# Grouping the products with V in a two-layer transformer kernel: two key tiles every second step

## The chip, the cores and the metric

The kernel runs on one core of a Trainium2 chip. The metric is the device time of one launch in microseconds; the kernel before has a median of 1705.26 us over three runs (1704.53 to 1706.09). Engine names in the profile: PE is TensorE, PEld its weight loads, DVE VectorE, ACT ScalarE, POOL GpSimd, SP the queue that issues DMAs.

## The reference

Two layers, each of attention and a mixture of experts, on x of 8 batches x 512 tokens x 128 features, all in float32. The change lies in the attention of layer 1, which works on the normalised x:

```python
cp = leaky_relu(einsum('btd,cd->btc', x, Wc) + bc)
q, k = cp[..., :128], cp[..., 128:256]     # 16 heads of 8
v = cp[..., 256:]                          # 16 heads of 64
scores = einsum('bqhd,bkhd->bhqk', q, k) / sqrt(8)
attn = softmax(scores)
out = einsum('bhqk,bkhd->bqhd', attn, v)
x = x + (x + leaky_relu(einsum('btv,dv->btd', out, Wo) + bo))
```

There is no causal mask in this layer: every query block of 512 meets all four key tiles of 128.

## The kernel before, in words

`attention1` writes out, for each engine by hand, one instruction stream over the same grid: `time` (the turn of a batch, -2 to 8), `p` (one of 8 pairs of heads) and `v` (one of 4 key tiles). One (time, p, v) is called a step; a turn has 32 of them. Engines meet by semaphores alone, and each engine takes its stream strictly in the order written.

In a step TensorE does the following, in this order:

- `scores(s, v)`, L1131 to L1139: two matmuls in bfloat16, one for each head of the pair, on rows 0 to 63 and 64 to 127 of the array. They write the two halves of the one scores tile `S`. Each half waits (`exp_done`) until ScalarE has taken the exponential of that half of the step before.
- `maxima(m, pair, v)`, L1141 to L1151: two matmuls for the row maxima of a head pair four pairs ahead, into one of two `WORK` banks, which VectorE reduces (L932).
- extra work, `aux(name, b)` or `project(...)`, in the steps that the table `AUX` names: projections to values (VA, VB), queries and keys (Q, K), transposes of x (XT) and of the maxima (MT), column sums of the probabilities (SUM), the output projection (PJA, PJB) and its transpose (PTR). All of it goes through one PSUM bank, `AX1`. The next user waits (`aux_free`) until VectorE or ScalarE has emptied it.
- `values(n)`, L1153 to L1165: the product with V of the step two before, in float32, one matmul for each head on columns 0 to 63 and 64 to 127 of the array. The four key tiles of a head pair accumulate in the one bank `O`. The first of the four waits (`ou_done`) until ScalarE has copied the last pair's result out. A float32 matmul stands in the profile as two passes, so a call of `values` is four rows.

ScalarE's stream in a step (L1104 on): in v = 2 `keep`, the copy of the last head pair's `O` (L1050, it waits for `pv_done` of all four key tiles); then `exponent` (L1041), which writes the probabilities of the step into one of six `PT` buffers and so waits for `pv_done` of six steps before; then its share of emptying `AX1` (L1060 for MT, L1069 for Q and K, L1075 and L1078 for the output projection). VectorE's stream: `reduce` of the step (L932), the leaky step of the values of the step before (L949), and its share of emptying `AX1` (L942 values, L954 Q and K, L971 XT, L977 SUM). GpSimd adds up probabilities by pairs of key tiles (L876), multiplies with the reciprocals (L884) and splits numbers into bfloat16 parts (L851, L855).

The table of extra work, by (p, v): even steps have SUM3 (0,2), MT1 (1,0), SUM0 (2,2), PJB (3,2), SUM1 (4,2), XT (5,0), Q (5,2), K (6,0), SUM2 (6,2) and the first half of PJA (7,2); odd steps have VB0 (0,3), VB1 (1,1), VB2 (1,3), VB3 (2,1), MT2 (2,3), the first half of PJB (3,1), PTR (4,1), MT3 (4,3), VA0 (5,1), VA1 (5,3), VA2 (6,1), MT0 (6,3), VA3 (7,1) and the second half of PJA (7,3).

Of the kernel before, what the change touches and what calls it, by code (L numbers as in the profile page):

```python
# [15 lines left out]
TT = T // P  # L16
NT = B * TT
HEADS = 16
PAIRS = HEADS // 2
# [582 lines left out]
def attention1(nc, ctx, X, MV, RSTD, C, w, scratch, ffn_out):  # L602
# [6 lines left out]
    SLOTS = B * PAIRS  # L609
    GROUPS = SLOTS // 2  # L610
    RING = 6

    buffers = ExitStack()

    def sb(name, shape, dt=F32):
        return buffers.enter_context(nc.sbuf_tensor(L + name, shape, dt))
# [13 lines left out]
    def aux_at(time, p, v):  # L630
        return [(n, time + off) for (pp, vv, n, off) in AUX if (pp, vv) == (p, v) and 0 <= time + off < B]
# [14 lines left out]
    def slot_at(time, p):  # L646
        s = PAIRS * time + p
        return s if 0 <= s < SLOTS else None

    def max_pair(time, p):  # L650
        return slot_at(time, p + 4) if p < 4 else slot_at(time + 1, p - 4)
# [5 lines left out]
    with buffers:  # L657
# [10 lines left out]
        MT = sb("max_rows", [2 * PARTS, 2, 2, T], BF16)  # L668
        PT = sb("probs", [P, RING, 2, T])
        PS = sb("prob_sums", [P, 3, 2, 2, T])  # L670
# [67 lines left out]
        with nc.Block() as block:  # L738
# [107 lines left out]
            def _(pool):  # L846
# [23 lines left out]
                def add_keys(s, c):  # L870
                    n = TT * s + 2 * c
                    if c == 0 and s >= 3:
                        g = (s - 3) // 2
                        pool.wait_ge(aux_full, aux_turn[(f"SUM{g % 4}", g // 4)] + 1)
                    pool.wait_ge(exp_done, 2 * (n + 2))
                    pool.tensor_tensor(PS[:, s % 3, c], PT[:, n % RING], PT[:, n % RING + 1], ALU.add)\  # L876
                        .then_inc(ps_done, 1)
# [154 lines left out]
            def _(act):  # L1032
                def exponent(s, v):
                    n = TT * s + v
                    if n >= RING:
                        old = n - RING
                        act.wait_ge(pv_done, old + 1)
                        act.wait_ge(ps_done, old // 2 + 1)
                    for half in range(2):
                        act.wait_ge(s_full, 2 * n + half + 1)  # L1040
                        act.activation(PT[:, n % RING, half, :], S[:, half, :], ACT.Exp,  # L1041
                                       scale=scale).then_inc(exp_done, 1)
# [85 lines left out]
            def _(pe):  # L1128
                def scores(s, v):
                    n = TT * s + v  # L1130
                    b, p = divmod(s, PAIRS)  # L1131
                    if v == 0 and p % 2 == 0:
                        pe.wait_ge(m_loaded, MROWS * (s // 2 + 1))
                    for half in range(2):
                        r = 64 * half
                        if n >= 1:
                            pe.wait_ge(exp_done, 2 * (n - 1) + half + 1)
                        pe.matmul(S[:, half, :], KA[r:r + KZ, b % 2, p, v * P:(v + 1) * P],  # L1138
                                  QA[r:r + KZ, b % 2, p, :], start=True, stop=True).then_inc(s_full, 1)  # L1139

                def maxima(m, pair, v):  # L1141
                    b, p = divmod(pair, PAIRS)
                    if m >= 2:
                        pe.wait_ge(w_free, m - 1)
                    if p == 0 and v == 0:
                        pe.wait_ge(stacked, STACKED * (b + 1))
                    for half in range(2):
                        r = 64 * half
                        i = pe.matmul(WORK[:, m % 2, half, :], QA[r:r + KQ, b % 2, p, v * P:(v + 1) * P],  # L1149
                                      KA[r:r + KQ, b % 2, p, :], start=True, stop=True)  # L1150
                    i.then_inc(w_full, 1)  # L1151

                def values(n):  # L1153
                    s, kt = divmod(n, TT)
                    b, p = divmod(s, PAIRS)
                    if kt == 0 and s >= 1:
                        pe.wait_ge(ou_done, s)
                    if p % 4 == 0:
                        pe.wait_ge(leaky, leaky_turn[(f"V{'AB'[p // 4]}{kt}", b)] + 1)
                    pe.wait_ge(exp_done, 2 * n + 2)  # L1160
                    for half in range(2):
                        at = DV * (2 * p + half)
                        i = pe.matmul(O[DV * half:DV * half + DV, :], V[:, kt, at:at + DV], PT[:, n % RING, half, :],  # L1163
                                      start=(kt == 0), stop=(kt == TT - 1))
                    i.then_inc(pv_done, 1)  # L1165

                def project(b, chunks, name):
                    if b == 0 and chunks[0] == 0:
                        pe.wait_ge(weights, LANDED)
                    for c in chunks:  # L1170
                        pe.wait_ge(norm_done, PAIRS * b + c + 1)
                        i = pe.matmul(AX1[:, :], WO[:, c, :], CT[:, c, :], start=(c % 4 == 0), stop=(c == 3))
                    if chunks[-1] == 7:
                        i = pe.matmul(AX1[:, :], identf[:, :], PA[:, :], start=False, stop=True)
                    if chunks[-1] % 4 == 3:
                        i.then_inc(aux_full, 1)
# [47 lines left out]
                for time in TIMES:  # L1224
                    for p in range(PAIRS):
                        for v in range(TT):
                            s, pair = slot_at(time, p), max_pair(time, p)
                            if s is not None:
                                scores(s, v)
                            if pair is not None:  # L1230
                                maxima(m, pair, v)
                                m += 1
                            if (p, v) == (3, 1) and 0 <= time - 1 < B:
                                pe.wait_ge(aux_free, aux_turn[("PJB", time - 1)])
                                project(time - 1, (4, 5), "PJB")
                            if (p, v) == (7, 2) and 0 <= time < B:
                                pe.wait_ge(aux_free, aux_turn[("PJA", time)])
                                project(time, (0, 1), "PJA")
                            for name, b in aux_at(time, p, v):
                                aux(name, b)  # L1240
                            n = TT * (PAIRS * time + p) + v - 2
                            if 0 <= n < TT * SLOTS:
                                values(n)


E = 8
# [545 lines left out]
def program(nc, a, out):  # L1792
    with ExitStack() as ctx:
# [33 lines left out]
        def rstd(tag):  # L1827
            step = sem(f"{tag}_rstd_step")
            rooted = sem(f"{tag}_rooted")
            with nc.Block() as block:  # L1830
# [17 lines left out]
                def _(act):  # L1848
# [6 lines left out]
        moe(nc, ctx, 0, X, MV, RSTD, C, {k[7:]: v for k, v in a.items() if k.startswith("L0_ffn")},  # L1855
            xbuf[0], ybuf[0])
        attention1(nc, ctx, X, MV, RSTD, C,
                   {k[8:]: v for k, v in a.items() if k.startswith("L1_attn")}, scratch[1],
                   ybuf[0][0:B * T].rearrange("(t p) d -> p t d", p=P))
# [40 lines left out]
```

## Time and profile before

| | us |
|---|---|
| median of three runs | 1705.26 |
| the profiled execution | 1696.6 |
| its span in the trace | 1694.8 |
| TensorE busy (matmuls) | 1301.0, 77% of the span |
| VectorE busy | 900.9, 53% |
| ScalarE busy | 775.1, 46% |
| GpSimd busy | 807.7, 48% |
| first scores of layer 1 to the last | 701.55 to 1329.53 |

Busy times overlap, so their shares do not add up. A timeline row is one instruction or a run of like ones: its start and length in us, the engine, the line, the operation, what it writes and reads, the count, and in brackets how long the engine stood idle before it and what released it. A row's length covers the pipeline behind a matmul too, so successive rows of TensorE overlap by some 0.07 to 0.17 us; what a group costs is the distance from its start to the next row's start.

### The profile page before, as it was taken

What the parts mean: (1) busy time and instruction counts of PE and PEld (TensorE: products, weight loads), DVE (VectorE), ACT (ScalarE), POOL (GpSimd) and SP (SyncE); (2) the same over time, 40 slices, a digit from 0 to 9 for tenths busy, and PEclk for the clock granted to TensorE, in tenths of its full rate; (3) what the DMA queues carried; (4) which work ended last, traced back from release to release, by engine and by line L of the source; (5) the groups of instructions that cost most, each with busy time, mean ns of one, the idle gap of its engine ahead of it and who ended that gap; (6) DMA issues with size and microseconds to landing.
All of it is one profiled execution on the core that took longest, in us unless ns stands there. A gap on an engine that the chain in (4) does not pass through costs nothing. (4 is left out here: it accounts for less than half of the span.)

```text
span 1694.8 us, 24631 instructions
## 1 busy us (share of the span) xinstructions
PE 1301.0 (77%) x8202; PEld 592.8 (35%) x8202; DVE 900.9 (53%) x1562; ACT 775.1 (46%) x1507; POOL 807.7 (48%) x861
## 2 busy tenths in 40 slices
PE   3798898897409931899999999999999740079991
PEld 1344444443408830222222222222222240068881
DVE  3667777772502215777777777867775051022223
ACT  1476767774204421365666565666556210033330
POOL 4233333331063421367676666767666406734441
PEclk9999999997559975699999999999999855589996
DMA  4233333310055742213131314141311104137765
GB/s 109 58 97 96 96 95 92 91 37 1 9 138 148 201 130 58 50 34 80 30 84 27 83 28 86 39 81 46 64 28 28 39 1 128 50 110 202 204 185 160
DMA packets 144571, 140.85 MB, mean 83 GB/s; under 512 B 24112, under 2 KB 118768, under 8 KB 141392
## 3 DMA queue, kind: packets, MB, share of 16 engines
q1 hardware_dynamic: 125216, 118.79, 28.8%
q0 software_dynamic: 7104, 14.66, 2.5%
q10 hardware_dynamic: 12144, 6.03, 1.3%
q8 instruction: 60, 0.98, 0.2%
q14 instruction: 47, 0.39, 0.1%
HBM read 98.17 MB, written 40.47 MB: 82 GB/s over the span
## 5 line engine op out<-in xcount | busy, mean ns | idle before, releaser
L876 POOL TENSOR_TENSOR A_prob_sums<-A_probs 128x1024 f32<-128x1024 f32 x128 | 302.5, 2364 | 185.1 <-ACT A_probs L1041 159.9
L932 DVE TENSOR_REDUCE A_neg_max<-A_work 128x2 f32<-128x1024 f32 x256 | 312.2, 1222 | 124.1 <-PE A_work L1149 123.0
L1041 ACT ACTIVATE A_probs<-A_scores 128x512 f32<-128x512 f32 x512 | 277.7, 596 | 178.4 <-PE A_scores L1138 174.3
L1163 PE MATMUL A_o<-A_probs,A_v 128*64 128x512 f32 x1024 | 276.6, 619 | 2.4 <-ACT A_ctxT L1050 2.4
L1673 ACT ACTIVATE F_hT<-F_hp,F_w 128x256 f32<-128x256 f32 x252 | 105.2, 470 | 300.3 <-PE F_hp L1641 298.8
L422 ACT ACTIVATE A_probs<-A_scores 128x512 f32<-128x512 f32 (+1 forms) x384 | 179.5, 521 | 74.2 <-PE A_scores L497 74.1
L1733 POOL DMA_INDIRECT results<-F_ys,F_xs x126 | 121.2, 962 | 163.5 <-DVE F_ys L1696 143.5
L1630 PE MATMUL F_tp<-identf,F_xs 128*128 128x128 f32 x126 | 26.3, 296 | 174.2 <-DMA F_xs<-x_slots 174.1
L1149 PE MATMUL A_work<-k_stack,q_stack 48*128 48x512 bf16 x512 | 106.0, 394 | 36.0 <-DMA k_stack<-qk_scratch 31.1
L1641 PE MATMUL F_hp<-F_xsT,F_w 128*128 128x256 f32 x504 | 123.4, 389 | 0.2
L1651 PEld LDWEIGHTS F_yp<-F_w,F_hT 128*128 128x128 f32 x1008 | 122.1, 192 | 3.1
L1651 PE MATMUL F_yp<-F_w,F_hT 128*128 128x128 f32 x1008 | 122.4, 275 | 0.0
L333 DVE TENSOR_REDUCE A_neg_max<-A_work 128x8 f32<-128x1024 f32 x64 | 78.5, 1226 | 82.4 <-PE A_work L515 82.4
L1690 DVE TENSOR_TENSOR F_y_biased<-F_yp,F_b 128x256 f32<-128x256 f32 x63 | 26.8, 425 | 166.0 <-PE F_yp L1651 166.0
L1684 DVE COPY F_xsT<-F_tp 128x256 f32<-128x256 f32 x63 | 26.5, 421 | 154.2 <-PE F_tp L1630 153.2
L1138 PE MATMUL A_scores<-q_stack,k_stack 64*128 64x512 bf16 x512 | 107.4, 388 | 0.0
L1723 POOL DMA_INDIRECT x_slots<-F_xn,F_slot x96 | 92.5, 964 | 29.6 <-issue 28.4
L497 PE MATMUL A_scores<-q_stack,k_stack 64*128 64x512 bf16 (+3 forms) x512 | 96.3, 314 | 13.0 <-ACT A_probs L422 7.8
L1138 PEld LDWEIGHTS A_scores<-q_stack,k_stack 64*128 64x128 bf16 x512 | 29.4, 93 | 208.9 <-issue 111.4
L1163 PEld LDWEIGHTS A_o<-A_probs,A_v 128*64 128x64 f32 x1024 | 50.9, 135 | 143.6 <-issue 89.5
L297 POOL TENSOR_SCALAR_AFFINE_SELECT A_probs<-A_probs 128x256 f32<-128x256 f32 x64 | 26.0, 406 | 150.5 <-ACT A_probs L422 150.5
L1641 PEld LDWEIGHTS F_hp<-F_xsT,F_w 128*128 128x128 f32 x504 | 93.2, 195 | 11.9 <-DVE F_xsT L1684 1.0
(211 smaller groups left out, 1976.2 us busy)
## 6 DMA issues: line engine op xcount, KB each, us to landing
A_recip<-A_recips SPq DMA_DIRECT2D x64, 256.0 KB, 4.0
F_w<-in_L_ffn_w SPq DMA_DIRECT2D x63, 258.0 KB
F_w<-in_L_ffn_w SPq DMA_DIRECT2D x63, 256.0 KB
qk_scratch<-A_qk_parts SPq DMA_DIRECT2D x64, 192.0 KB, 3.1
k_stack<-qk_scratch SPq DMA_DIRECT2D x192, 64.0 KB
x_slots<-zero SPq DMA_DIRECT2D x16, 520.0 KB, 3.8
F_xs<-x_slots SPq DMA_DIRECT2D x63, 130.0 KB
q_stack<-qk_scratch SPq DMA_DIRECT2D x32, 192.0 KB
```

The lines of the kernel that those rows point to most:

```text
L422: act.activation(PT[:, s % 4, half, at:at + width], S[:, half, 0:width], ACT.Exp, scale=scale).then_inc(exp_done, 1)
L497: i = pe.matmul(S[:, half, at:at + T - kt * P], KA[r:r + KZ, b % 2, p, kt * P:(kt + 1) * P], QA[r:r + KZ, b % 2, p, kt * P:T], start=True, ...
L876: pool.tensor_tensor(PS[:, s % 3, c], PT[:, n % RING], PT[:, n % RING + 1], ALU.add)\
L932: dve.tensor_reduce(M[:, g % 2, v, 2 * i:2 * i + 2], WORK[:, m % 2], AX.X, ALU.max, negate=True).then_inc(w_free, 1)
L1041: act.activation(PT[:, n % RING, half, :], S[:, half, :], ACT.Exp, scale=scale).then_inc(exp_done, 1)
L1138: pe.matmul(S[:, half, :], KA[r:r + KZ, b % 2, p, v * P:(v + 1) * P], QA[r:r + KZ, b % 2, p, :], start=True, stop=True).then_inc(s_full, 1)
L1149: i = pe.matmul(WORK[:, m % 2, half, :], QA[r:r + KQ, b % 2, p, v * P:(v + 1) * P], KA[r:r + KQ, b % 2, p, :], start=True, stop=True)
L1163: i = pe.matmul(O[DV * half:DV * half + DV, :], V[:, kt, at:at + DV], PT[:, n % RING, half, :], start=(kt == 0), stop=(kt == TT - 1))
L1641: i = pe.matmul(HP[:, 2 * u + half, a * TS:(a + 1) * TS], W1[:, m, c * P:(c + 1) * P], XST[:, u, :], start=True, stop=True)
L1651: i = pe.matmul(YP[:, u, s * P:(s + 1) * P], HT[:, u, c, s * P:(s + 1) * P], W2[:, m, c, :], start=(c == 0), stop=(c == HC - 1))
L1673: act.activation(HT[:, u, c, :], HP[:, 2 * u + c // 2, (c % 2) * TS:(c % 2 + 1) * TS], func, bias=W1[:, m, H + c:H + c + 1]).then_inc(h_do ...
L1733: pool.indirect_dma_start(ybuf, bass.IndirectOffsetOnAxis(ap=XS[:, m, c, D:D + 1].bitcast(U32), axis=0), YS[:, u, c, :], None).then_inc(y_ ...
```

## The change

In layer 1's attention, `values` is called for no key tile in the even steps (v = 0 and 2), and for two key tiles, one behind the other, in the odd steps (v = 1 and 3): there, behind the step's scores, maxima and extra work, the key tiles of three and two steps before.

```diff
+    BURST = 2
...
-                            n = TT * (PAIRS * time + p) + v - 2
-                            if 0 <= n < TT * SLOTS:
-                                values(n)
+                            if v % BURST == 1:
+                                last = TT * (PAIRS * time + p) + v - 2
+                                for n in range(last - BURST + 1, last + 1):
+                                    if 0 <= n < TT * SLOTS:
+                                        values(n)
```

The streams of the other engines stay as they were. On TensorE, at the start of a turn (p = 0, v = 0 to 2 of turn 1), this stood before; A_scores is `scores`, A_work `maxima`, A_o `values`, A_aux extra work:

```order
L1138 MATMUL A_scores<-q_stack,k_stack 128x512 x2
L1149 MATMUL A_work<-k_stack,q_stack 128x512 x2
L1163 MATMUL A_o<-A_probs,A_v 64x512 x2
L1138 MATMUL A_scores<-q_stack,k_stack 128x512 x2
L1149 MATMUL A_work<-k_stack,q_stack 128x512 x2
L1163 MATMUL A_o<-A_probs,A_v 64x512 x2
L1138 MATMUL A_scores<-q_stack,k_stack 128x512 x2
L1149 MATMUL A_work<-k_stack,q_stack 128x512 x2
L1215 MATMUL A_aux<-A_prob_sums,A_ones 32x512 x8
L1163 MATMUL A_o<-A_probs,A_v 64x512 x2
```

At the same place there now stands (all lines are one further down):

```order
L1139 MATMUL A_scores<-q_stack,k_stack 128x512 x2
L1150 MATMUL A_work<-k_stack,q_stack 128x512 x2
L1139 MATMUL A_scores<-q_stack,k_stack 128x512 x2
L1150 MATMUL A_work<-k_stack,q_stack 128x512 x2
L1164 MATMUL A_o<-A_probs,A_v 64x512 x4
L1139 MATMUL A_scores<-q_stack,k_stack 128x512 x2
L1150 MATMUL A_work<-k_stack,q_stack 128x512 x2
L1216 MATMUL A_aux<-A_prob_sums,A_ones 32x512 x8
L1139 MATMUL A_scores<-q_stack,k_stack 128x512 x2
L1150 MATMUL A_work<-k_stack,q_stack 128x512 x2
```

In the first two steps, which have no extra work, the second step's scores now follow the first step's maxima directly, and four matmuls of `values` stand together; the sums are now followed by scores.

The second place is p = 5, v = 2 and 3 to p = 6, v = 0 of turn 0, with the projections to queries (first L1202 row), to values (L1208) and to keys (second L1202 row). Before:

```order
L1138 MATMUL A_scores<-q_stack,k_stack 128x512 x2
L1149 MATMUL A_work<-k_stack,q_stack 128x512 x2
L1202 MATMUL A_aux<-A_xT,A_w_c 128x512
L1163 MATMUL A_o<-A_probs,A_v 64x512 x2
L1138 MATMUL A_scores<-q_stack,k_stack 128x512 x2
L1149 MATMUL A_work<-k_stack,q_stack 128x512 x2
L1208 MATMUL A_aux<-A_w_c,A_xT 128x512
L1163 MATMUL A_o<-A_probs,A_v 64x512 x2
L1138 MATMUL A_scores<-q_stack,k_stack 128x512 x2
L1149 MATMUL A_work<-k_stack,q_stack 128x512 x2
L1202 MATMUL A_aux<-A_xT,A_w_c 128x512
```

Now:

```order
L1139 MATMUL A_scores<-q_stack,k_stack 128x512 x2
L1150 MATMUL A_work<-k_stack,q_stack 128x512 x2
L1203 MATMUL A_aux<-A_xT,A_w_c 128x512
L1139 MATMUL A_scores<-q_stack,k_stack 128x512 x2
L1150 MATMUL A_work<-k_stack,q_stack 128x512 x2
L1209 MATMUL A_aux<-A_w_c,A_xT 128x512
L1164 MATMUL A_o<-A_probs,A_v 64x512 x4
L1139 MATMUL A_scores<-q_stack,k_stack 128x512 x2
L1150 MATMUL A_work<-k_stack,q_stack 128x512 x2
L1203 MATMUL A_aux<-A_xT,A_w_c 128x512
```

Between the two users of the bank `AX1`, the query and the value projection, there now stand only the scores and the maxima of one step.

## Rows read from the trace of the kernel before

**Rows 1.** The page: granted clock by slice, and the products with V.

```profile
PEclk9999999997559975699999999999999855589996
...
L1163 PE MATMUL A_o<-A_probs,A_v 128*64 128x512 f32 x1024 | 276.6, 619 | 2.4 <-ACT A_ctxT L1050 2.4
```

**Rows 2.** Busy time by engine in one stretch (PE, PEld, DVE, ACT, POOL; clock; DMA).

```profile
1064.00:1136.00 72.00, 71.63 (x364) 18.21 (x362) 55.47 (x65) 43.17 (x78) 53.07 (x40) 1.00 0.28 57
```

**Rows 3.** TensorE's timeline, turn 5 from its start, and turn 6's first row.

```profile
1103.04 0.39 PE L1138 MATMUL A_scores<-q_stack,k_stack 64*128 64x512 bf16 x2
...
1103.58 1.08 PE L1163 MATMUL A_o<-A_probs,A_v 128*64 128x512 f32 x4
1104.59 0.48 PE L1138 MATMUL A_scores<-q_stack,k_stack 64*128 64x512 bf16 x2
...
1105.22 1.08 PE L1163 MATMUL A_o<-A_probs,A_v 128*64 128x512 f32 x4
1106.23 0.39 PE L1138 MATMUL A_scores<-q_stack,k_stack 64*128 64x512 bf16 x2
...
1110.17 1.12 PE L1208 MATMUL A_aux<-A_w_c,A_xT 128*128 128x512 f32 x2
...
1112.24 0.39 PE L1138 MATMUL A_scores<-q_stack,k_stack 64*128 64x512 bf16 x2
...
1114.87 1.12 PE L1208 MATMUL A_aux<-A_w_c,A_xT 128*128 128x512 f32 x2
...
1183.72 0.39 PE L1138 MATMUL A_scores<-q_stack,k_stack 64*128 64x512 bf16 x2
```

**Rows 4.** ScalarE's timeline beside it: exponentials, and a copy of maxima.

```profile
1103.55 1.09 ACT L1041 ACTIVATE A_probs<-A_scores 128x512 f32<-128x512 f32 x2 [0.72 <-PE A_scores L1138]
...
1113.71 1.00 ACT L1060 ACTIVATE A_max_rows<-A_aux 6x1024 bf16<-6x1024 bf16 x1
```

**Rows 5.** TensorE's timeline, two successive scores in turn 7, without maxima.

```profile
1309.13 0.39 PE L1138 MATMUL A_scores<-q_stack,k_stack 64*128 64x512 bf16 x2
...
1310.46 0.70 PE L1138 MATMUL A_scores<-q_stack,k_stack 64*128 64x512 bf16 x2
```

**Rows 6.** TensorE's timeline, the end of the stage: three products with V together.

```profile
1331.77 2.79 PE L1163 MATMUL A_o<-A_probs,A_v 128*64 128x512 f32 x12
1334.49 1.92 PE L1215 MATMUL A_aux<-A_prob_sums,A_ones 128*32 128x512 f32 x16
```

**Rows 7.** Timelines of VectorE and TensorE, turn 5: who empties the aux bank.

```profile
1106.88 1.23 DVE L932 TENSOR_REDUCE A_neg_max<-A_work 128x2 f32<-128x1024 f32 x1 [0.33 <-PE A_work L1149]
1108.76 0.69 DVE L977 COPY A_sums<-A_aux 128x512 f32<-128x512 f32 x1 [0.65 <-PE A_aux L1215]
...
1156.44 0.39 PE L1138 MATMUL A_scores<-q_stack,k_stack 64*128 64x512 bf16 x2
...
1159.67 1.12 PE L1208 MATMUL A_aux<-A_w_c,A_xT 128*128 128x512 f32 x2
...
1158.86 0.75 DVE L954 SCALAR_TENSOR_TENSOR A_qk<-A_aux,A_b_qk,A_qk 128x512 f32<-128x512 f32 x1
...
1167.06 0.39 PE L1138 MATMUL A_scores<-q_stack,k_stack 64*128 64x512 bf16 x2
...
1168.85 1.37 DVE L949 SCALAR_TENSOR_TENSOR A_v<-A_v 128x512 f32<-128x512 f32 x1
1170.15 0.68 DVE L977 COPY A_sums<-A_aux 128x512 f32<-128x512 f32 x1
```

**Rows 8.** TensorE's timeline, turn 5: the step with the transpose of x, and VA0.

```profile
1151.48 0.39 PE L1138 MATMUL A_scores<-q_stack,k_stack 64*128 64x512 bf16 x2
...
1154.37 1.12 PE L1208 MATMUL A_aux<-A_w_c,A_xT 128*128 128x512 f32 x2 [0.15 <-DVE A_xT L971]
```

**Rows 9.** Layer 0: busy times of one stretch, and TensorE's timeline at its beginning.

```profile
84.00:88.00 4.00, 4.00 (x32) 1.78 (x31) 2.46 (x6) 3.04 (x6) 1.20 (x5) 0.57 0.01 2
...
83.63 0.68 PE L574 MATMUL A_aux<-identf,A_o_raw 128*128 128x128 f32 x4 [1.09 <-DVE A_qk_rest L358]
```

## The prediction

> **What bounds the kernel now.** I read the page first for the stage, then the windows for its limit, then TensorE's, ScalarE's and VectorE's timelines side by side. The page's clock row is at or near full speed through layer 1's attention (slices 18 to 31 of 40), and one row shows the 1024 matmul passes of the products with V, "O" from here on [rows 1]. In the window of 72 us TensorE is busy for 71.63 us at a granted clock of 1.00; VectorE, ScalarE and GpSimd stand at 55, 43 and 53 us [rows 2]. So this stage is TensorE's, and whatever makes TensorE stand still there is paid in full.
>
> One turn of a batch is 32 steps, 16 pairs of an even step a and an odd step a+1. Turn 5 begins at 1103.04 and turn 6 at 1183.72: 80.68 us [rows 3]. Inside a step the group behind the maxima starts 0.54 after the scores (1103.04 to 1103.58), and an O occupies 1.01 up to the next scores (1103.58 to 1104.59) [rows 3].
>
> The wait that matters is hidden at present. There is one scores tile per half, so the scores of step n+1 wait until ScalarE has taken the exponentials of step n, half by half. The exponentials of the scores of 1103.04 start at 1103.55 and both are done at 1104.64 [rows 4]: 1.60 after the scores began. The next scores began at 1104.59, and their row is 0.48 long instead of 0.39 [rows 3]: the second half came 0.09 late, at 1104.69, some 0.05 behind the exponential. So **scores to scores takes at least 1.65 us**, and the O between them (with 0.54 ahead of it) fills 1.55 of that. Where steps lack the maxima's product the same shows: 1309.13 to 1310.46 is 1.33, and the second row is 0.70 long, 0.31 more than 0.39; its second half started 1.64 after the first scores [rows 5].
>
> **What the change does to a pair.** Only TensorE's order changes; instructions, operands and DMAs are the same in number. The O of the even step goes behind the odd step's maxima and extra work, and two O stand together. Everything on the other engines keeps its order. The queue behind the moved O is the next scores, which wait on exponentials, not on O. ScalarE's copy of O waits for the fourth O of a head pair, in the odd step as before, and a probability buffer is needed again only six steps later: nothing new waits there.
>
> *The gain.* Between O and scores TensorE takes 1.01; three O in a row at the stage's end take 1331.77 to 1334.49, 2.72, so two at 0.86 and one at 1.00 [rows 6]. Two together cost 0.86 + 1.01 = 1.87; **one change between kinds of product, 0.15, is saved in a pair**.
>
> *The loss.* Take a pair from its scores on; let s be the time at which the group behind the odd step's maxima begins. Before, the pair is s + (extra work) + 1.01 long; after, s' + (extra work) + 1.87. So a pair changes by **0.86 + (s' - s)**: the moved O has to be paid in full, unless its removal lets the odd step begin earlier. It could begin up to 1.01 earlier. What holds it:
>
> - *Even step without extra work: 6 pairs of 16.* The exponentials hold it: s' = 1.65 + 0.53 = 2.18; s was 1105.22 - 1103.04 = 2.18 [rows 3]. Change +0.86 each, 5.2 in all.
> - *Query and key projections: 2 pairs.* The odd step's values product needs the same aux bank, which ScalarE and then VectorE empty: s was 1156.44 to 1159.67, 3.23, because VectorE's last reading of the bank, begun at 1158.86, held it [rows 7]. That chain begins with the scores, not with O, so s' is 3.23 too. +0.86 each, 1.7.
> - *Sums of probabilities: 4 pairs.* s was 1106.23 to 1110.17, 3.94 [rows 3]. VectorE's copy out of the bank runs from 1108.76 for 0.69 [rows 7]: 3.22 after the scores, and the bank's next user can start some 0.07 later, at s' = 3.29. +0.21 each for three of them, 0.6. In the fourth a leaky step of 1.37 beside GpSimd's work delays the copy to 1170.15, plus 0.68, which is 3.77 after its scores at 1167.06 [rows 7]; behind GpSimd's long subtraction I expect it again, s' about 3.9, +0.8.
> - *Row maxima: 1 pair.* s was 1112.24 to 1114.87, 2.63 [rows 3]. ScalarE's copy runs from 1113.71 for 1.00 [rows 4], so s' is 2.47 + 0.07 = 2.54. +0.8.
> - *Transpose of x: 1 pair.* Before, 1151.48 to 1154.37 is 2.89 [rows 8]. The copy stands behind a reduction of 1.23, begun 0.65 after the scores [rows 7], and takes 0.68, so s' is 0.65 + 1.23 + 0.68 + 0.05 = 2.6. +0.5.
> - *Output projections: 2 pairs.* The even part is 1.9 long or more, nothing is emptied in between: s' = s - 1.01, and the pair gains 0.15 each, -0.3.
>
> Sum of a turn: 5.2 + 1.7 + 0.6 + 0.8 + 0.8 + 0.5 - 0.3 = 9.3 us. Eight turns give 74.4. The first pair has no O (-0.9); turn 0 lacks two of the covered pairs (+1.7) and has three already held by ScalarE (-1); turns 6 and 7 swap some classes for one another, within 0.5 in sum. I take **+74 us**.
>
> The profiled execution took 1696.6 us (span 1694.8), 8.7 below the median of 1705.3. The added stall is a count of waits, so I add it to the median: **1779 us**.
>
> *Not shown before.* No row has extra work directly followed by scores, since an O always stood between. I priced that change like extra work to O. From below it is that, from above it adds the 0.15 of O to scores; only the pairs that nothing else holds feel it, 2 x 8 x 0.15 = 2.4 us. The second unknown is how early the aux bank is free. From below, it never holds a pair: ten pairs gain 0.15, and a turn is 5.2 - 1.5 = 3.7, 29 us in all, 1734. From above, it holds every pair that empties the bank as long as before: 14 x 0.86 - 0.3 = 11.7 a turn, 94 us, 1799. I stand between, nearest the copies' rows.
>
> **The rivals.**
> *The bank holds all pairs:* 1799 as above. For it speaks that VectorE has 55 of 72 us in hand work and takes reductions in order; against it that the pace falls by a tenth, which gives VectorE slack. Own range 1790 to 1805.
> *The extra work covers fully:* 1734. For it speaks that the sums' rows leave 0.65 idle ahead of the copy [rows 7]; against it that query, key and maxima are held by chains that begin with the scores.
> *Faster:* the wait for the exponentials is not what starts the odd scores, and only the saved change counts: 128 pairs x 0.15 = 19 us, 1686. It decides where less than 0.15 a pair stays uncovered. Against it: a row that came late by 0.09 with a whole O in between [rows 3]. The Trainium skill, "TensorEngine Tiling (Array Packing)", section Key Properties, says that changing the tiling mode drains TensorE; by that rule alone the change would give these 19 us. The trace agrees on the 0.15 and not on the sum, as the wait is the larger.
> *The clock falls:* TensorE now idles about 0.6 us and again 0.4 in many pairs. In layer 0 a stretch with a gap of 1.09 us ahead of the transposes was followed by a granted clock of 0.57 for 4 us [rows 9]. Once in each of 48 pairs without extra work that is 48 x 4 x 0.43 = 83 us more, 1862. Against it: most of these gaps are shorter; only those behind a held bank, about 1.0 in the query and key pairs, come near. The Trainium skill, "TensorE: Matmul & The Clock Gate", section What's actually happening, makes the throttled clock the default that only activity releases; by it this rival is real, and no row here has this pattern of gaps.
> *No effect:* the order above moves 128 O for certain, so this needs two equal errors.
>
> **How the numbers follow.** Forecast 0.66, own range 1767 to 1791 (0.1 either way on each of 15 pairs a turn). Bank holds all 0.14, covers fully 0.09, faster 0.03, clock 0.07, none 0.01. The forecast and the first rival make 0.80, so the range goes from 1755, where the fourth sum and half of the held chains are covered after all, to 1802, the upper bound with the 2.4. A measurement here tells 0.2%, some 3.4 us, from no change: faster 0.03, within 0.01, slower 0.96.
>
> **What would show it.** A turn of about 90 us instead of 80.68; the four O passes of a product in groups of eight lasting about 1.9; TensorE idle ahead of the odd scores for some 0.5 us, released by ScalarE's exponentials, six times a turn, and ahead of the odd extra work, released by VectorE or ScalarE, eight times; TensorE's busy time unchanged or a little less; the granted clock still 1.00 there; layer 0 and both expert layers as before. I am wrong if the odd scores start 0.6 after the even ones, if the turn differs by less than 4 us, if clock falls appear in the stage, or if time moves outside it.

## The result, and the profile after

The changed kernel's median is 1773.46 us over four runs (1770.66 to 1775.92) beside 1704.89 for the kernel before: a ratio of 1.0409, 95% interval 1.0371 to 1.0447. It is slower by 68.6 us by the medians. The profiled execution took 1770.66 us, with a span of 1768.9 against 1694.8.

The page of the changed kernel, the same rows as [rows 1] and TensorE's busy time:

```profile
PE 1306.8 (74%) x8170; PEld 608.5 (34%) x8202; DVE 883.3 (50%) x1562; ACT 774.2 (44%) x1507; POOL 797.5 (45%) x861
...
PEclk9999999996569955999999999999999965579996
```

The work is the same; TensorE's 1301.0 us are now 1306.8 in a longer span. Below, one turn by the windows view, and then the whole stage from the first scores to the last (PE, PEld, DVE, ACT, POOL; clock; DMA):

```profile
1151.21:1241.43 90.22, 81.37 (x402) 22.68 (x400) 57.67 (x69) 49.22 (x90) 54.87 (x43) 1.00 0.23 52
...
705.20:1403.40 698.20, 627.51 (x3070) 173.36 (x3068) 429.17 (x513) 378.56 (x690) 422.66 (x323) 1.00 0.22 49
```

A turn is 90.22 us where it was 80.68, and TensorE stands idle for 8.85 of it; in [rows 2] it stood idle for 0.37 of 72. The clock is 1.00 throughout, the higher of its two levels (2.4 GHz). The stage is 698.2 us long, before 628.0 (from 701.55 to 1329.53): +70.2 of the span's 74.1. Of the rest, 3.65 lies before the first scores, in code that did not change; over the runs of this study the first scores came anywhere from 697.4 to 710.3.

TensorE's timeline at the start of turn 5, which answers to [rows 3]:

```profile
1151.20 0.39 PE L1139 MATMUL A_scores<-q_stack,k_stack 64*128 64x512 bf16 x2
1151.43 0.38 PE L1150 MATMUL A_work<-k_stack,q_stack 48*128 48x512 bf16 x2
1152.36 0.88 PE L1139 MATMUL A_scores<-q_stack,k_stack 64*128 64x512 bf16 x2 [0.55 <-ACT A_probs L1042]
1152.85 0.60 PE L1150 MATMUL A_work<-k_stack,q_stack 48*128 48x512 bf16 x2
1153.38 1.94 PE L1164 MATMUL A_o<-A_probs,A_v 128*64 128x512 f32 x8
1155.25 0.39 PE L1139 MATMUL A_scores<-q_stack,k_stack 64*128 64x512 bf16 x2
```

The odd scores come 1.16 us after the even ones, released by ScalarE's exponentials. Their row is 0.88 long, 0.49 more than usual, since the second half waits on: 1.16 + 0.49 = 1.65 from scores to scores. The two products start 2.18 after the pair's first scores, as before (1103.04 to 1105.22), and take 1.87 instead of 1.01. That is the whole loss of such a pair: 4.05 instead of 3.19.

The pairs with query and key projections, and VectorE beside them:

```profile
1210.59 0.39 PE L1139 MATMUL A_scores<-q_stack,k_stack 64*128 64x512 bf16 x2
...
1213.82 1.13 PE L1209 MATMUL A_aux<-A_w_c,A_xT 128*128 128x512 f32 x2 [0.88 <-DVE A_qk L955]
1214.87 1.94 PE L1164 MATMUL A_o<-A_probs,A_v 128*64 128x512 f32 x8
...
1217.28 1.12 PE L1203 MATMUL A_aux<-A_xT,A_w_c 128*128 128x512 f32 x2
1218.34 0.44 PE L1139 MATMUL A_scores<-q_stack,k_stack 64*128 64x512 bf16 x2
```

Here the odd step's value projection waits 0.88 for VectorE's reading of the aux bank and starts 3.23 after the scores, the 3.23 of before [rows 7]. The last two rows hold the price that no row of before had shown: extra work directly followed by scores takes 1.06, as much as extra work followed by a product with V.

The change by pairs, in us against the same pair before (distance between the scores rows of successive even steps; turns 1, 2, 4 and 5 agree within 0.01; sums 0 to 3 are the steps SUM0 to SUM3, in head pairs 2, 4, 6 and 0):

| pairs of a turn | forecast | measured |
|---|---|---|
| 6 without even extra work | +0.86 each | +0.86 four times, +0.82, +0.85 |
| query, key | +0.86 each | +0.86 each |
| sums 3, 0, 1 | +0.21 each | +0.19 each |
| sums 2, the forecast's fourth | +0.8 | +1.13 |
| maxima | +0.8 | +0.76 |
| transpose of x | +0.5 | +0.56 |
| output projection, 2 | -0.15 each | -0.15 each |
| turn | +9.3 | +9.54 |

### The profile page after: what moved, and what is told of

Its sections match the earlier page's. It is cut to its first block and busy times, and to the rows that moved or that the text cites. A ratio compares the mean times of both kernels' runs of the same rounds, so it can differ in the third digit from the quotient of the medians.

```text
span 1768.9 us, 24599 instructions
## 1 busy us (share of the span) xinstructions
PE 1306.8 (74%) x8170; PEld 608.5 (34%) x8202; DVE 883.3 (50%) x1562; ACT 774.2 (44%) x1507; POOL 797.5 (45%) x861
## 5 line engine op out<-in xcount | busy, mean ns | idle before, releaser
L1164 PE MATMUL A_o<-A_probs,A_v 128*64 128x512 f32 x1024 | 247.7, 605 | 0.0
L1139 PE MATMUL A_scores<-q_stack,k_stack 64*128 64x512 bf16 x512 | 128.6, 388 | 39.4 <-ACT A_probs L1042 32.3
L1150 PE MATMUL A_work<-k_stack,q_stack 48*128 48x512 bf16 x512 | 115.9, 393 | 33.2 <-DMA k_stack<-qk_scratch 28.4
L1164 PEld LDWEIGHTS A_o<-A_probs,A_v 128*64 128x64 f32 x1024 | 62.2, 136 | 143.5 <-issue 118.5
```

## The experiments

**Which pairs pay.** The theory: a pair pays 0.86 for the moved product, less what its odd step begins earlier. The rival: two products in a row cost more by themselves, alike in every pair. Two runs split the change between the pairs without even extra work and the others (the second has `not in` for `in`):

```diff
+last = TT * (PAIRS * time + p) + v - 2
+if (p, v // 2) in ((0, 0), (1, 1), (2, 0), (3, 0), (4, 0), (7, 0)):
+    due = (last - 1, last) if v % 2 else ()
+else:
+    due = (last,)
+for n in due:
+    values(n)
```

> Two products with V together only in the 6 pairs of a turn whose even step has no extra work; the other 10 pairs as before the change. My theory (each pair pays 0.86 us for the moved product, less what the odd step begins earlier; here the wait for the exponentials lets it begin no earlier): these 6 pairs gain 0.83 to 0.86 us each, the other 10 stay within 0.05, a turn is about 80.7 + 5.1 = 85.8 us, the time about 41 us over the kernel before. Rival (two products behind one another cost more by themselves, about the same in every pair, 9.5 / 16 = 0.6 us): 3.6 us a turn, 28 us in all.

> The complement: two products together only in the 10 pairs whose even step has extra work. My theory: query and key pairs +0.86 each, sums +0.2 three times and +1.1 once, maxima +0.76, transpose +0.56, output projection -0.15 twice; a turn about 80.7 + 4.4 = 85.1 us, the time about 35 us over the kernel before, and with the first experiment's it adds up to the whole change. Rival (about 0.6 us in every pair): 6 us a turn, 47 us in all, and the output projection's pairs longer, not shorter.

The first took 1.0199 of the time before (1.0153 to 1.0245), the second 1.0180 (1.0136 to 1.0224). In the first the six pairs paid +0.82 to +0.86 and the others 0.00, and two of its turns were 85.79 and 85.80: as the theory said. Other turns were 87.7 to 88.0, because in head pair 2 the idle pair paid +1.09 and the sums beside it, which had not been touched, +1.70. In the second every pair but one paid what it pays in the full change, to 0.01; the sums of head pair 2 paid +0.75 instead of +0.19, so that a turn was 85.67 and not 85.1. No pair paid 0.6 for grouping alone, and the output projections' pairs got shorter. The rival falls by the pairs. The times alone would not have decided: the first run lay 34.5 us over the kernel before by the medians (41 by the theory, 28 by the rival), the second 33.3 (35 and 47). That these two add up to 67.8 beside the whole change's 68.6 is partly luck, as in the traces the two stages are 42.8 and 37.7 us longer, beside 70.2, since head pair 2 paid more in each. What the neighbours did in head pair 2 was not forecast; its cause is taken up below.

**Without the wait for the exponentials.** Two kernels take most of the exponentials away (a single instruction for 32 columns of each half), one of them with the order before, the other with the change:

```diff
-for half in range(2):
-    act.wait_ge(s_full, 2 * n + half + 1)
-    act.activation(PT[:, n % RING, half, :], S[:, half, :], ACT.Exp, scale=scale).then_inc(exp_done, 1)
+act.wait_ge(s_full, 2 * n + 2)
+act.activation(PT[:, n % RING, :, 0:32], S[:, :, 0:32], ACT.Exp, scale=scale).then_inc(exp_done, 2)
```

> The kernel before, but ScalarE takes the exponential of 32 of the 512 query columns of each half, in one instruction for both halves; the other columns of the probabilities stay at 1. So the exponentials are left out for the most part. It is the base for the next run. Both theories: TensorE was the bound anyway, a turn is 80.0 to 80.7 us.

> The change with the same short exponentials (most of them left out). My theory: scores to scores now takes about 1.05 us instead of 1.65, so in the 6 pairs without even extra work the odd step begins about 0.5 earlier than in the last run, and these pairs pay +0.3 to +0.4 instead of +0.86; the pairs held by the aux bank stay (query, key +0.86; maxima +0.5). A turn is 6 to 6.5 us longer than in the last run, where the change itself cost 9.5. Rival (two products together cost more by themselves): still 9.5.

The base took 1.0050 of the time before (0.9998 to 1.0101), the change with short exponentials 1.0224 (1.0173 to 1.0274, two runs). The base's usual turn was 81.16 and not 80.0 to 80.7: its sums 2 paid +1.13 there. Its turns 3, 4 and 6 were longer than that, with head pair 2 late, so turns 1, 2 and 5 are compared. TensorE's timeline of the change with short exponentials, at the start of turn 5:

```profile
1128.97 0.39 PE L1141 MATMUL A_scores<-q_stack,k_stack 64*128 64x512 bf16 x2
...
1129.79 0.39 PE L1141 MATMUL A_scores<-q_stack,k_stack 64*128 64x512 bf16 x2 [0.21 <-ACT A_probs L1044]
...
1130.32 1.94 PE L1166 MATMUL A_o<-A_probs,A_v 128*64 128x512 f32 x8
```

Scores to scores is 0.82 here, the products start 1.35 after the first scores, and the pair pays +0.13 against its base, less than the 0.3 to 0.4 expected, as the short exponential was shorter than I took it to be. Four of the six idle pairs paid +0.12 or +0.13, one -0.04, and the one of head pair 2 +0.83. Query and key still paid +0.86, the maxima +0.48, as forecast. A turn grew from 81.16 to 86.32, by 5.2 instead of 9.5; 6 to 6.5 were expected. The sums of head pair 2 (+1.88) and head pair 6 (-0.87, against the base's +1.13) moved beside it, as VectorE's work fell elsewhere. So the wait for the exponentials is what these pairs pay for, head pair 2 apart, where two leaky steps of 2.4 us beside GpSimd's additions make VectorE late.

**The aux bank.** The next run puts the two products ahead of the odd extra work:

```diff
+if v % BURST == 1:
+    last = TT * (PAIRS * time + p) + v - 2
+    for n in range(last - BURST + 1, last + 1):
+        if 0 <= n < TT * SLOTS:
+            values(n)
 if (p, v) == (3, 1) and 0 <= time - 1 < B:
...
 for name, b in aux_at(time, p, v):
     aux(name, b)
-if v % BURST == 1:
...
```

> As the change, but in the odd step the two products stand ahead of the extra work, not behind it. My theory (in 8 pairs the odd extra work waits for the one aux bank, and the two products can pass that time): the 6 pairs without even extra work stay at +0.86 against before; query and key pairs turn from +0.86 to between -0.2 and +0.1, the sums to between -0.15 and +0.1, maxima to about +0.4, transpose to about +0.2; a turn about 80.7 + 5 = 86 us, some 40 us over the kernel before instead of 69. Rival (the bank does not hold these pairs, two products cost more by themselves): a turn stays at about 90 us.

It took 1.0358 (1.0300 to 1.0416), 60 us over the kernel before by the medians instead of 40. Most held pairs turned as the theory said: sums -0.15 or +0.16, key +0.05, maxima +0.41, query +0.08 in most turns (+0.26 and +0.74 in two). The transpose's pair did not: it paid +0.63, where +0.2 was expected. And a turn was 88.3 to 90.2, not 86, which I had missed: the extra work now stands directly ahead of the next pair's scores, and its emptying on ScalarE ahead of their exponentials. ScalarE's and TensorE's rows at the pair behind the maxima of head pair 6:

```profile
1217.88 0.39 PE L1139 MATMUL A_scores<-q_stack,k_stack 64*128 64x512 bf16 x2
...
1219.52 0.86 PE L1139 MATMUL A_scores<-q_stack,k_stack 64*128 64x512 bf16 x2 [1.04 <-ACT A_probs L1042]
...
1217.98 1.01 ACT L1061 ACTIVATE A_max_rows<-A_aux 6x1024 bf16<-6x1024 bf16 x1 [1.46 <-PE A_aux L1192]
1218.90 1.05 ACT L1042 ACTIVATE A_probs<-A_scores 128x512 f32<-128x512 f32 x2
```

The scores of 1217.88 get their exponentials at 1218.90, 1.02 later instead of the usual 0.51, behind the copy of maxima. This pair and the one behind the maxima of head pair 2 paid +1.34 instead of +0.86. Once, in turn 1, the latter paid 2.99; that was not followed further.

**The fourth sums.** In the change these rows of VectorE, GpSimd and TensorE stand together (scores at 1222.92):

```profile
1224.72 1.76 DVE L950 SCALAR_TENSOR_TENSOR A_v<-A_v 128x512 f32<-128x512 f32 x1
1226.40 0.68 DVE L978 COPY A_sums<-A_aux 128x512 f32<-128x512 f32 x1
...
1223.79 2.14 POOL L852 TENSOR_TENSOR A_qk<-A_qk,A_qk_parts 128x1024 f32<-128x1024 f32 x1
...
1227.14 0.61 PE L1192 MATMUL A_aux<-identb,A_max_parts 128*6 128x128 bf16 x8 [1.21 <-DVE A_sums L978]
```

The leaky step takes 1.76 us, against 0.68 elsewhere, and ends 0.55 after GpSimd's subtraction. The next run lets VectorE empty the bank first:

```diff
+for name, b in aux_at(time, p, v):
+    evacuate(name, b)
 for name, b in aux_at(*step_before(time, p, v)):
     if name[0] == "V":
         leaky_values(name, b)
-for name, b in aux_at(time, p, v):
-    evacuate(name, b)
```

> As the change, but on VectorE the emptying of the aux bank stands ahead of the leaky step of the values of the step before. My theory for the pair of the fourth sums (its row maxima wait because the leaky step, slowed beside GpSimd's subtraction, stands ahead of the copy): that pair falls from +1.13 us against before to about +0.2, the query and key pairs by 0.1 at most; a turn about 89.2 us instead of 90.2, some 7 us less than the change in all. Rival (the sums themselves or the copy come late): no difference.

It took 1.0338 (1.0289 to 1.0388); a turn was 89.26, and the pair fell from +1.13 to +0.19. The query pair stayed at +0.86, the key pair went to +0.83. So the order on VectorE was the cause.

**Filling the wait.** The next run moves extra work into the even steps and groups everywhere (shown are the entries of the table that move and the condition for the first half of PJB):

```diff
-(1, 3, "VB2", 0), (2, 1, "VB3", 0), (4, 1, "PTR", -1), (7, 1, "VA3", 1)
+(1, 2, "VB2", 0), (2, 0, "VB3", 0), (4, 0, "PTR", -1), (7, 0, "VA3", 1)
-if (p, v) == (3, 1) and 0 <= time - 1 < B:
+if (p, v) == (3, 0) and 0 <= time - 1 < B:
```

> As the change, but five pieces of extra work are moved from the odd to the even step of their pair: VB2, VB3, the first half of PJB, PTR and VA3. My theory: they then fill the wait for the exponentials. Pairs with VB3, VA3 and PJB: from +0.86 against before to -0.2, unless the aux bank is not free yet for VB2 and VB3, whose predecessors stand closer (then up to +0.9 in these two); PTR +0.1. A turn between 85.3 and 88 us, the time 35 to 55 us over the kernel before. Rival (the wait for the exponentials is not what the 6 pairs pay): a turn stays at 90 us.

It took 1.0260 (1.0229 to 1.0290), 46 us over the kernel before by the medians, with turns of 86.5 to 87.5. The pairs with VB3, VA3 and the output projection went from +0.86 to -0.20, -0.20 and -0.25; VB2's to +0.15 to +0.32 and PTR's to +0.26, and the sums of head pair 2 behind them to +0.90. Where something fills the wait between the scores and the bank is free, the two products gain.

**Grouping only where it pays.** Head pairs 3 and 7 alone, with VA3 and the first half of PJB in the even step, and a control for the order on VectorE:

```diff
+if (p == 3 and time >= 1) or (p == 7 and (time < 7 or v > 1)):
+    due = (last - 1, last) if v % 2 else ()
+else:
+    due = (last,)
```

> The kernel before with products grouped by two only in head pairs 3 and 7 of a turn, where extra work covers the wait: VA3 and the first half of PJB are moved to the even step (in turn 0 pair 3, and in turn 7 the first half of pair 7, stay as before, as they have no extra work), and VectorE empties the aux bank ahead of the leaky step. My theory: these four half pairs change by -0.25, -0.15, -0.20 and -0.15 us, the others by 0.05 at most; a turn is 79.9 instead of 80.7 us, the time some 6 us (0.3 per cent) under the kernel before. Rival (grouping never gains): no turn under 80.6.

> The kernel before with VectorE emptying the aux bank ahead of the leaky step, and nothing else: the control for the last run. My theory: a product stands between the two users of the bank, so a turn changes by less than 0.3 us either way.

In turns 1 to 6 the four half pairs changed by -0.25, -0.15, -0.20 and -0.15, and undisturbed turns were 79.89. Yet the time was 1.0037 (1.0010 to 1.0063) of before, where 6 us less had been expected; the control's was 1.0023 (1.0000 to 1.0046), with turns of 80.65. Three turns were 84.1 to 85.8, the control had one of 86.6 and one of 83.1, and the kernel before one of 83.1. VectorE in the first of the long turns:

```profile
876.91 0.25 DVE L962 RECIPROCAL A_recip_fold<-A_sums_fold 128x16 f32<-128x16 f32 x1 [2.88 <-DMA A_sums_fold<-A_sums]
...
878.76 1.98 DVE L950 SCALAR_TENSOR_TENSOR A_v<-A_v 128x512 f32<-128x512 f32 x1
...
883.52 2.49 DVE L950 SCALAR_TENSOR_TENSOR A_v<-A_v 128x512 f32<-128x512 f32 x1
```

VectorE stands at the reciprocals until the fourth sums are back from memory: 10.0, 10.2 and 9.8 us after they were copied out of the bank in the three long turns, 8.4 to 8.6 in the others. Late by that, its leaky steps meet GpSimd's additions and take 1.8 to 2.6 us. Most of this way is a wait in SP's list, which goes in order. SP in the same turn, with the sums' store, the loads of the maxima and the load that brings the sums back:

```profile
867.38 0.57 SPq L782 DMA_DIRECT2D A_sums<-A_sums  x1
872.20 1.47 SPq L757 DMA_DIRECT2D q_stack<-A_max_rows  x2
875.35 0.35 SPq L790 DMA_DIRECT2D A_sums_fold<-A_sums  x1
```

The load goes out 7.97 us behind the store and lands after 1.55; in an undisturbed turn of the kernel before it goes out some 6.8 behind the store and lands after 1.6 to 1.8. In the second long turn it goes out in time and needs 3.27 to land; in the third it goes out 0.55 late and needs 2.41. A long landing has a companion in the traces: of 448 such loads in the fourteen traces, the 386 beside which no packet of an instruction queue moved (q8 and q14 on the page) landed in 1.49 to 1.85 us, and the 40 that took longer, 1.86 to 3.70, all had such a packet of 8 or 16 KB beside them. No run took these packets away, so they are a likely cause and not a shown one.

The last pair of runs takes the reciprocals one step later, with and without grouping:

```diff
-if v == 1 and group_after(s, 3) is not None:
+if v == 2 and group_after(s, 3) is not None:
     reciprocals(group_after(s, 3))
```

> Products grouped by two only in head pairs 3 and 7 as two runs ago, without the swap on VectorE, and VectorE takes the reciprocals of the sums one step later (v = 2, not 1). My theory: the four half pairs again change by -0.25, -0.15, -0.20 and -0.15 us; the turns of 84 to 86 us in that run came from VectorE standing at the reciprocals of the fourth sums when their round trip through memory took 10 us instead of 8.5; one step later it stands there less or not at all, so disturbed turns cost under 2 us more than the others. A turn is 79.8 to 80 us, the time 6 to 10 us under the kernel before (0.4 to 0.6 per cent). Rival (something else lengthens those turns): some turns are still 83 us or more, and the time is not under the kernel before.

> The kernel before with the reciprocals one step later, and nothing else: the control. My theory: a turn is 80.5 to 80.7 us with no turn over 82, the time 0 to 4 us under the kernel before. Rival: as there, one or two turns of 83 us or more.

With grouping in the two head pairs the time was 0.9921 of before (0.9883 to 0.9958), median 1693.65 beside 1709.69: faster than the kernel before and the changed one. Its full turns were 79.97 to 80.15, none longer. The control was at 0.9971 (0.9942 to 1.0000) and had one turn of 84.01, whose sums were 12.8 us away; so it met the rival's expectation of a long turn. SP's list around the beginning of that turn (786.94) shows that the edit itself made this delay:

```profile
784.60 0.33 SPq L794 DMA_DIRECT2D A_recips<-A_recip_fold  x1
...
787.37 3.12 SPq L763 DMA_DIRECT2D qk_scratch<-A_qk_parts  x4
...
797.28 0.57 SPq L781 DMA_DIRECT2D A_sums<-A_sums  x1
798.63 1.48 SPq L756 DMA_DIRECT2D q_stack<-A_max_rows  x2
804.55 0.34 SPq L789 DMA_DIRECT2D A_sums_fold<-A_sums  x1
```

VectorE now takes the reciprocals of the third sums 2.61 us ahead of a turn's beginning, where in the kernel before it was 7.3 to 7.7 ahead. SP stores them first, then the next queries and keys, and only behind these the fourth sums: 8.9 to 10.4 after the turn's beginning instead of 6.44, in each of the turns 1 to 6. The sums were away for 10.4 to 12.8 us in all six. Up to 11.2 that cost at most 0.1 us a turn, 11.6 and 11.7 cost 0.4 and 0.6, and 12.8 cost 3.3. In the grouped run the third reciprocals came 4.98 ahead and the store went out at 6.69 to 8.27, so the two runs differ by more than the grouping.

How much of the 0.8% is grouping and how much the chance that its runs had fewer long turns is not settled: by the rows, grouping and the moved work give 0.75 us a turn, some 5 to 6 us, and the intervals of the two runs overlap between 0.9942 and 0.9958.

**Head pair 2 once more.** VectorE's and GpSimd's rows of the first experiment, turn 1 (85.79 long) and then turn 2 (87.73), at the leaky step behind the reciprocals:

```profile
795.05 0.68 DVE L950 SCALAR_TENSOR_TENSOR A_v<-A_v 128x512 f32<-128x512 f32 x1
...
795.05 2.90 POOL L877 TENSOR_TENSOR A_prob_sums<-A_probs 128x1024 f32<-128x1024 f32 x1 [1.44 <-ACT A_probs L1042]
...
880.86 2.88 DVE L950 SCALAR_TENSOR_TENSOR A_v<-A_v 128x512 f32<-128x512 f32 x1
...
880.84 2.35 POOL L877 TENSOR_TENSOR A_prob_sums<-A_probs 128x1024 f32<-128x1024 f32 x1 [1.44 <-ACT A_probs L1042]
```

The two instructions come due together, and one waits for the other. In turn 1 the leaky step takes its usual 0.68 us, and the addition is done after 2.90 instead of 2.35. In turn 2 the addition goes first by 0.02, and the leaky step takes 2.88; the next one then meets the next addition (2.38), and the user of the bank behind it waits. The leaky step stands behind the reciprocals, and the fourth sums were away for 8.57 us in turn 1 and 8.58 in turn 2. With 8.43 to 8.46 (turns 4, 6 and 7) it went first, with 8.60 and 9.20 (turns 5 and 3) it did not. So some hundredths of a microsecond decide which turns are long. The +0.75 of the second experiment is of the same kind: there a leaky step of 1.39 us beside GpSimd's multiplication (L885) stands ahead of the copy of the sums in each of the turns 1 to 7.

The last run is the first experiment with the leaky step cut to 32 columns (the other columns are left out):

```diff
-dve.scalar_tensor_tensor(of, of, 0.01, of, ALU.mult, ALU.max).then_inc(leaky, 1)
+dve.scalar_tensor_tensor(of[:, 0:32], of[:, 0:32], 0.01, of[:, 0:32], ALU.mult, ALU.max).then_inc(leaky, 1)
```

> The first experiment with the leaky step of the values cut to 32 of 512 columns (for the rest it is left out). My theory: there the pairs of head pair 2 paid +1.09 and +1.70 because VectorE was late after two leaky steps of 2.4 to 2.9 us beside GpSimd's additions, and the next user of the aux bank waited; without them they pay +0.86 and 0.0 to 0.05, and a turn is 85.7 to 85.9 instead of 87.7 us. Rival (late for another reason, such as the sums' transfers): a turn stays at 87.7.

It was executed once, in 1741.22 us. In turn 5 the two pairs paid +0.86 and 0.00 instead of +1.09 and +1.70, and three of the turns were 85.76; but turn 2 still paid +1.42 in the sums and was 87.18, and turn 3 was 87.82. Turn 5 is no proof of the theory: its sums were away for 8.44 us instead of 8.60, and the leaky step went ahead of the addition, as it did with all its columns in turns 1 and 4 of the first experiment, which paid +0.86 and 0.00 too. In turn 2 the sums were away for 8.64, and the addition went first:

```profile
896.44 2.37 DVE L950 SCALAR_TENSOR_TENSOR A_v<-A_v 128x32 f32<-128x32 f32 x1
...
901.59 0.17 DVE L950 SCALAR_TENSOR_TENSOR A_v<-A_v 128x32 f32<-128x32 f32 x1
...
896.41 2.35 POOL L877 TENSOR_TENSOR A_prob_sums<-A_probs 128x1024 f32<-128x1024 f32 x1 [0.47 <-ACT A_probs L1042]
```

The same 32 columns take 0.17 us alone and 2.37 when GpSimd's addition has started 0.03 before. The step waits for that instruction, however small it is, so cutting it could not free the pair. So the rival holds in part: the way of the sums decides which instruction goes first, and the wait for the other engine is what the pair then pays. Turn 3, with sums 9.3 us away, was not followed further.

## Why the prediction was right or wrong, step by step

The direction and the mechanism were right, and the time fell within the range: 1779 forecast, 1773.5 measured, and +9.3 a turn forecast beside +9.54. Several terms missed, and some of the misses cancelled.

- *TensorE's stage, paid in full:* right. The stage carries 70.2 of the 74.1 us between the two profiled spans. That 74.1 is the forecast's own +74 is luck, as 3.65 of it lies ahead of the stage.
- *Scores to scores 1.65:* right, 1.16 + 0.49, and the pairs without even extra work pay 0.86. Shortening the exponentials took most of that away.
- *Two products at 1.87:* right, 1153.38 to 1155.25. Pairs with full cover gain the 0.15. By the rule of the Trainium skill quoted there ("TensorEngine Tiling (Array Packing)", section Key Properties) alone the kernel would have been 19 us faster; the trace agrees with the 0.15 a pair and shows a wait that outweighs it.
- *The bank holds eight pairs:* right in kind. Mis-sized was the term for the fourth sums, +0.8 against +1.13, since the leaky step took 1.76 and not 1.37. For the transpose the forecast's own working (0.86 + 2.6 - 2.89) gives +0.57, where it wrote +0.5; +0.56 was measured.
- *Eight turns alike, +74:* too large by 4 for the stage. Turns 1, 2, 4 and 5 give 1.0 more than forecast; turns 0, 6 and 7 (+8.76, +8.88, +7.28) give 2.8 less than three times 9.3 with the corrections; and turn 3 gives 2.2 less, as the kernel before had a turn of 83.10 there, which the forecast's unit of 80.68 left out. In the changed kernel the sums of that turn came back after 9.0 us and its length is 90.23, as the others': nothing was lost there. The correction for pairs already held in turn 0 was too small: three pairs that stood at 6.30, 3.99 and 3.43 before, instead of 3.19, paid +0.10, +0.16 and +0.62 instead of +0.86 each, 1.7 less in all where the forecast took off 1.
- *The stall added to the median:* the medians differ by 68.6, not 74. The kernel before had a median 8.7 above its profiled execution, the changed kernel only 2.8 above its own. That late sums lengthen turns of the one and not of the other, as in turn 3, would fit; with one trace of each it is not shown.
- *Busy time unchanged or less:* wrong in sign. It is 81.37 instead of 80.31 a turn. Where the second half of a call of `scores` waits, the two halves run one behind the other and not side by side: in a turn the scores are busy for 15.81 instead of 13.13 and the maxima behind them for 14.21 instead of 12.84, and the products with V for 30.99 instead of 34.52.
- *The clock stays:* right, 1.00 in the stage. Gaps of 0.10 to 1.21 us cost no clock here.

## What to carry to other kernels

A piece of work that stands between a producer and the next use of its single buffer is often there as cover: before moving it, measure the loop that it hides (here 1.65 us from scores to scores) and ask what will stand there instead. A saved switch on an engine is worth having only where something else already fills that loop: grouped in 4 of 16 pairs, with other work moved into the wait, it gained 0.75 us a turn by the rows; grouped in all 16 it cost 9.5. The moved work's new neighbours matter too: the next user of a shared bank, and the strict order on the engine that empties it, decided eight pairs.

## What the runs showed of the hardware

VectorE's leaky step, which reads both its inputs from SBUF, and a GpSimd instruction on SBUF do not run beside each other. A leaky step that comes second lasts until the GpSimd instruction has ended, whether it has 512 columns (1.76 us beside the subtraction, done 0.55 after it) or 32 (2.37 beside an addition, done 0.05 after it, 0.17 alone). In all fourteen traces every leaky step of over 0.75 us had such an instruction ahead of it and ended 0.54 or 0.55 behind it, or 0.04 to 0.05 with 32 columns. An addition that comes second waits as well: up to 2.90 us instead of 2.35. The Trainium skill, "SBUF — State Buffer", section SBUF: two separate sides, calls the port pair of the two engines an exclusive lock that is held for the whole instruction, with the loser blocked; the rows agree with that. Reductions out of PSUM kept their 1.2 us beside the same GpSimd instructions.

The way of the fourth sums out to memory and back took 8.2 to 8.9 us in most turns and 9.0 to 12.8 in others, in the kernel before too. Most of it is the wait of the load behind other entries of SP's list, in order; the load itself landed in 1.49 to 1.85 us where no packet of an instruction queue moved beside it, and in up to 3.70 where one did. A turn with late sums cost 2.4 us in the kernel before and up to 5.9 in the control for the order on VectorE, since VectorE stands at the reciprocals in between.
